# Row normalisation of the attention loop issued by GpSimd instead of VectorE, and the first o tile's split copies one step earlier

**Profiler page.** One profiled execution on the slowest core, in us unless ns is written; L12 is line 12 of the kernel. 1 busy time (PEld: TensorE's weight loads), 2 busy tenths in 40 slices (PEclk: granted clock), 3 DMA queues, 4 the chain that ended last, 5 costly groups with the idle time before them and its releaser, 6 DMA issues.

```text
span 2207.8 us, 42446 instructions
## 1 busy us (share of the span) xinstructions
PE 2118.2 (96%) x14627; PEld 1686.4 (76%) x14627; DVE 1585.9 (72%) x4020; ACT 1565.0 (71%) x3501; POOL 301.9 (14%) x659
## 2 busy tenths in 40 slices
PE   6999999689999999999999999999999999999996
PEld 5778887467777777777777777777777777777774
DVE  5887877366767676767676868686868686868675
ACT  3544443187878787878787878787878787878784
POOL 0000000110202020202020202020202020202011
PEclk9999999799999999999999999999999999999999
DMA  6444342687777777777777777777778777777761
GB/s 234 158 158 155 123 162 80 125 143 128 141 134 138 129 139 132 138 129 140 136 136 132 134 136 134 134 135 134 135 133 136 136 134 132 136 136 133 134 100 45
DMA packets 149008, 297.18 MB, mean 135 GB/s; under 512 B 14514, under 2 KB 14546, under 8 KB 148690
## 3 DMA queue, kind: packets, MB, share of 16 engines
q1 hardware_dynamic: 137490, 256.97, 62.1%
q0 software_dynamic: 11328, 37.76, 6.2%
HBM read 110.12 MB, written 50.33 MB: 73 GB/s over the span
## 4 chain that ended last, share of the span: by engine, by line
PE 68%; issue 14%; ACT 8%; DVE 7%; DMA 1%; POOL 0%; SPq 0%; DVEq 0%; ACTq 0%; POOLq 0%
PE bank L615 26%; PE bank L661 16%; PE bank L645 11%; PE bank L630 9%; ACT prob L886 4%; PE bank L535 2%; ACT probT L786 2%; DVE prob L1180 2%; PE bank L552 2%; DVE z L1145 1%; PE bank L653 1%; PE bank L587 1%; DVE st_ln L1138 1%; DMA qp<-stage_q 1%; ACT v L860 1%
## 5 line engine op out<-in xcount | busy, mean ns | idle before, releaser
L1180 DVE CUSTOM_DVE_ANT_0 prob<-bank,adj_sb 128x512 f32<-128x512 f32 x1024 | 657.8, 685 | 130.2 <-PE bank L630 128.4
L886 ACT ACTIVATE prob<-prob,neg_max 128x512 f32<-128x512 f32 x1024 | 731.6, 724 | 9.3 <-DVE neg_max L1189 5.4
L786 ACT ACTIVATE probT<-bank 128x512 f32<-128x512 f32 x824 | 455.3, 594 | 311.9 <-PE bank L661 309.5
L661 PE MATMUL bank<-ident,prob 128*128 128x128 f32 x4096 | 542.8, 275 | 9.8 <-ACT probT L786 9.7
L661 PEld LDWEIGHTS bank<-ident,prob 128*128 128x128 f32 x4096 | 465.5, 140 | 110.6 <-issue 45.3
L630 PE MATMUL bank<-kp,qp 128*128 128x512 f32 x1024 | 347.2, 420 | 9.0 <-DVE row_max L1180 8.0
L1194 DVE COPY probT<-bank 128x512 f32<-128x512 f32 x200 | 136.3, 685 | 231.7 <-PE bank L661 231.7
L645 PE MATMUL bank<-probT,v 128*32 128x256 f32 x4096 | 247.6, 382 | 7.6 <-DVE probT L1194 6.8
L630 PEld LDWEIGHTS bank<-kp,qp 128*128 128x128 f32 x1024 | 176.0, 190 | 41.3 <-DVE row_max L1180 18.7
L615 PE MATMUL bank<-xT,wkT 128*128 128x512 f32 x768 | 204.7, 403 | 1.5 <-DVE xT L959 1.5
L645 PEld LDWEIGHTS bank<-probT,v 128*32 128x32 f32 x4096 | 123.2, 109 | 108.0 <-issue 44.8
(11 more groups left out here) (112 smaller groups left out, 2088.1 us busy)
## 6 DMA issues: line engine op xcount, KB each, us to landing
kp<-stage_k SPq DMA_DIRECT2D x256, 256.0 KB, 6.7
qp<-stage_q SPq DMA_DIRECT2D x256, 256.0 KB, 8.4
x_raw<-in_x_dram SPq DMA_DIRECT2D x16, 1024.0 KB, 7.5
adj_raw<-in_adj_t_dram SPq DMA_DIRECT2D x16, 1024.0 KB, 9.6
outT_spill<-outT SPq DMA_DIRECT2D x16, 1024.0 KB, 5.1
v<-outT_spill SPq DMA_DIRECT2D x16, 1024.0 KB, 15.3
z<-in_x_dram POOLq DMA_DIRECT2D x64, 256.0 KB, 4.5
adj_sb<-in_adj_dram SPq DMA_DIRECT2D x64, 256.0 KB, 8.1
```

The source lines that it names most:

```text
L661: ins = nc.tensor.transpose(t_bank[j % 2][:, mt * P:(mt + 1) * P], prob[:, s % 2, j, mt * P:(mt + 1) * P], ident[:, :])
L786: return nc.scalar.activation(dst, src, ACT.Copy, scale=scale)
L886: nc.scalar.activation(prob[:, s % 2, j, :], prob[:, s % 2, j, :], ACT.Exp, scale=2.0, bias=neg_max[:, s % 2, j:j + 1], accum_out=row_sum[ ...
L1180: nc.vector.tensor_tensor_reduce(prob[:, s % 2, j, :], s_bank[j][:, :], adj_sb[:, t, :], 1.0, LOWEST, ALU.add, ALU.max, row_max[:, g % 2, ...
```

**Timings so far.**

| what | us |
|---|---|
| median of three runs | 2211.66 (2209.36 to 2212.46) |
| the profiled execution's own span | 2207.8 |
| TensorE busy, of the span | 2118.2 (96%) |
| VectorE busy | 1585.9 (72%) |
| ScalarE busy | 1565.0 (71%) |
| GpSimd busy | 301.9 (14%) |
| VectorE, one normalisation of a tile (L1145), 700 to 2150 us | 0.530 mean, 105 of them |
| VectorE, one low half of an o tile (L959) | 0.686 mean, 53 of them |
| ScalarE, one high half of an o tile (L786) | 0.633 mean, 54 of them |

**Reference program.**

```python
def _layernorm(x, axis=-1, eps=1e-05):
    m = jnp.mean(x, axis=axis, keepdims=True)
    v = jnp.var(x, axis=axis, keepdims=True)
    return (x - m) / jnp.sqrt(v + eps)
...
    def _L1_gnn_ref(x, spatial_encoding, edge_encoding, Wq, Wk, Wv, Wo):
        ...
        a = jnp.einsum('bhnd,bhmd->bhnm', q, k) * scale + bias
        row_nonzero = jnp.any(a != 0, axis=-1, keepdims=True)
        a = jnp.where(row_nonzero, a, -jnp.inf)
        p = jax.nn.softmax(a, axis=-1)
        p = jnp.where(jnp.isnan(p), 0.0, p)
        o = jnp.einsum('bhnm,bhmd->bhnd', p, v)
        o = o.transpose(0, 2, 1, 3).reshape(B, N, D)
        return o @ Wo.T
    x = _layernorm(x + _L0_gnn_ref(x, adj, router_w, router_b, expert_w, bn_gamma, bn_beta), axis=-1)
    x = _layernorm(x + _L1_gnn_ref(x, adj, adj, Wq, Wk, Wv, Wo), axis=-1)
    return x
```

**Change tried.** In the loop, the row tiles of both layer norms are normalised by GpSimd, in the step in which it computes their reciprocal standard deviation. VectorE's `bn_aggr` gets a wait, so that mean and deviation of two tiles back have been read before their buffer is written again. The high half of the first o tile is taken by ScalarE in step 5 instead of 6, and its low half by VectorE in step 6 instead of 7. The norms before the loop and behind it stay on VectorE.

```diff
-Y_NORMED = {s + 1: i for s, i in Y_STEPS.items()}
...
-OT_STEPS = {0: 3, 6: 0, 8: 1, 12: 2}
+OT_STEPS = {0: 3, 5: 0, 8: 1, 12: 2}
...
+            def normalise(which, b, t, rstd_sem, done_sem):
+
+                pool.wait_ge(rstd_sem, NT * b + t + 1)
+                tile = (residual_tile if which else x1_tile)(b, t)
+                nc.gpsimd.tensor_scalar(z[:, tile, :], z[:, tile, :], mv_ln[:, which, t % 2, 0:1],
+                                        rstd[:, which, t % 2, 0:1], ALU.subtract, ALU.mult).then_inc(done_sem, 1)
...
                     if s in O_ADDED and not first:
                         layer_norm_rstd(1, b - 1, O_ADDED[s], f_mv, f_eps, f_rstd)
+                        normalise(1, b - 1, O_ADDED[s], f_rstd, f_done)
                     if s in O_NORMED and not first:
                         store_out(b - 1, O_NORMED[s])
                     if s in Y_STEPS and not last:
                         layer_norm_rstd(0, b + 1, Y_STEPS[s], y_mv, y_eps, y_rstd)
+                        normalise(0, b + 1, Y_STEPS[s], y_rstd, x1_done)
...
                 wait_apart(dve, st_sem, NT * b + t + 1)
+                need(dve, done_sem, NT * b + t - 1)
                 nc.vector.bn_aggr(mv_ln[:, which, t % 2, :], st_ln[:, which, t % 2, :]).then_inc(mv_sem, 1)
...
-                    if s in O_NORMED and not first:
-                        out_norm(b - 1, O_NORMED[s])
-                    if s in Y_NORMED and not last:
-                        x1_norm(b + 1, Y_NORMED[s])
```

More of the change, by code:

```diff
@@ L1132, in _, with norm_stats @@
             layer0_over(dve)
-            def norm_stats(which, b, t, sum_sem, st_sem, mv_sem, rstd_sem):
+            def norm_stats(which, b, t, sum_sem, st_sem, mv_sem, done_sem):
                 dve.wait_ge(sum_sem, NT * b + t + 1)
@@ L1155, in x1_stats @@
             def x1_stats(b, t):
-                norm_stats(0, b, t, y_sum, y_st, y_mv, y_rstd)
+                norm_stats(0, b, t, y_sum, y_st, y_mv, x1_done)
             def x1_norm(b, t):
@@ L1222, in out_stats1 @@
             def out_stats1(b, t):
-                norm_stats(1, b, t, f_sum, f_st, f_mv, f_rstd)
+                norm_stats(1, b, t, f_sum, f_st, f_mv, f_done)
             def out_norm(b, t):
```

**Estimate beforehand.** TensorE was taken to bound the loop. Two waits shortened by 0.7 to 0.9 us a graph, times 15, give 10 to 13 us: 2211.7 less 11.5 plus 2, about 2202 us, 2194 to 2213 for 8 in 10.

**After the run.** Change in run time: +1.4%.

The kernel with the change takes 2242.36 us (median of four, 2239.55 to 2244.86) against 2212.06 us before: a ratio of 1.0143, 95% interval 1.0131 to 1.0154, so 1.4% slower, some 30 us. The profiled execution has a span of 2237.7 us.

A forecast was written before the change was run, and what follows sets the result against it.

The forecast's parts named there:

- GpSimd's tile should cost about 1.1 us, as its nearest operation does: In the loop, one normalisation of a row tile on GpSimd takes about 1.1 us, the length of its nearest operation.
- It has the room, and each tile is needed a step or more later: In the loop, GpSimd has room for the normalisations, as each tile is needed a step or more later; no size given.
- Half to all of the second wait should go too: TensorE's 5.4 us wait for ScalarE's copies: half to all goes, as VectorE loses a 0.53 us normalisation in step 8.
- The first wait should vanish: TensorE's 6.3 us wait for VectorE's copy, once a graph at step 8's product with v, vanishes; it stood 0.48 us there.
- An estimated 0.15 us a graph: ScalarE waits in step 5 for the o product, some 1.8 us of delay; cost 0.15 us a graph, 2 in all.
- the way to a slower kernel: ScalarE's 1.8 us wait in step 5 reaches TensorE by 1.5 us in 15 graphs: about 2222 us; chance of slower 0.13.
- I take no slowing from the two engines working together: VectorE's operations beside GpSimd's keep their 0.68 us, so GpSimd and VectorE working together costs nothing.

**Why the prediction was wrong.**

The change made the kernel 1.4% slower, 2242.4 against 2212.1 us, where 2202 us and a gain of 0.4% had been forecast. The main cause is that GpSimd's normalisations stand in its in-order list ahead of a small flag that VectorE waits for in step 7 of the 16 steps of a graph. The flag marks softmax rows that are empty, and what VectorE has to do next frees a PSUM bank that TensorE needs. With the change VectorE waited 44.6 us for that flag in 13 graphs, before it had no such wait, and TensorE then waited 21.0 us for VectorE. From TensorE's product with v in step 6 to that in step 8 a graph took 15.44 us in the mean instead of 13.62: 25.5 of the 30 us, in 14 graphs. With the two normalisations of step 6 put behind the flag, and nothing else changed, the kernel took 2204.9 us, a ratio of 0.9977 (0.9967 to 0.9987) to the kernel before: the whole loss was that order.

The change has a second part: ScalarE and VectorE split the first tile of the o product's input into its high and low halves one step earlier. It is called the o split here. What each part did is shown by the mean time between the starts of TensorE's products with v, over the graphs 2 to 15. Beside it stand the median time and that of the kernel before in the same series (all us):

| kernel | step 4 to 6 | step 6 to 8 | step 8 to 10 | time; kernel before |
|---|---|---|---|---|
| before | 13.85 | 13.62 | 16.54 | |
| with the change | 13.99 | 15.44 | 16.72 | 2242.4; 2212.1 |
| normalisations on GpSimd, no o split | 13.85 | 16.22 | 17.29 | 2257.4; 2209.3 |
| o split alone | 13.99 | 13.06 | 16.54 | 2204.0; 2209.3 |
| change, one normalisation behind the flag | 13.99 | 13.45 | 16.54 | 2209.4; 2209.3 |
| change, GpSimd on 256 of 512 columns | 13.99 | 13.54 | 16.54 | 2210.7; 2209.3 |
| change, both normalisations of step 6 behind the flag | 13.99 | 13.06 | 16.56 | 2204.9; 2209.1 |
| change, GpSimd on one column | 13.99 | 13.05 | 16.55 | 2204.0; 2209.1 |

**"GpSimd's tile should cost about 1.1 us, as its nearest operation does": failed.** The nearest operation by size was a two-input subtraction of broadcast rows, 1.13 us. The normalisation, with two scalar columns and two operations, takes 2.14 us for 512 columns, 1.24 for 256 and 0.39 for one. VectorE does the same in 0.530 us, so GpSimd is 4.0 times slower. The Trainium skill, "GPSIMD Engine Reference", section 8 "Key points", puts VectorE at about twice GpSimd's speed in elementwise work; by that the tile would take 2 x 0.53 = 1.06 us, an estimate that is as short as the prediction's. The trace does not agree, and it decides.

**"It has the room, and each tile is needed a step or more later": the step that failed most.** The room was read from GpSimd's mean load, 14%, and the need from the tiles alone. What stands behind the tile in the same list was not looked at: stores, loads that wait for those stores, and the flag. In the graph that was followed, GpSimd issued the output store of step 4 3.8 us later than before, as normalisations stood ahead of it. The x load of step 5 had to wait until that store had landed, and all work of steps 5 and 6 came behind it at once. Before the change GpSimd had 1.60 us left when ScalarE released the flag; now three normalisations, 6.8 us, stood between that load and the flag, and it came 3.2 us late. The length alone did not decide it: with GpSimd normalising only 256 of the 512 columns, 1.24 us an operation, the loss was gone (2210.7 us, ratio 1.0001) but VectorE still waited 17.6 us for the flag, and the gain was not there either.

**"Half to all of the second wait should go too": failed.** This is TensorE's wait for ScalarE's copies of transposed softmax tiles, which was to shrink because VectorE loses a normalisation in step 8. Over 700 to 2150 us it was 5.4 us before and 5.2 after, 0.4 us a graph in both. VectorE did come earlier to the product that ScalarE waits for: ScalarE's wait there fell. But ScalarE then stands for TensorE's v product, two exponentials and a copy later, and TensorE's wait comes only in step 9, behind that. One graph of the run with both normalisations behind the flag:

```profile
1380.15 0.60 ACT L800 ACTIVATE v<-bank 128x512 f32<-128x512 f32 x1 [0.35 <-PE bank L629]
...
1383.17 1.15 PE L675 MATMUL bank<-ident,prob 128*128 128x128 f32 x8 [0.40 <-ACT probT L800]
```

These are ScalarE's waits over 700 to 2150 us in the same run; before, the first was 14.6 us and the last 13.8.

```profile
ACT v L800 <- PE bank L629: 19.4, 26, 1.1
ACT oT L800 <- PE bank L629: 16.4, 13, 1.6
ACT oT L800 <- DVE recip L1225: 7.9, 13, 0.6
```

5.9 us saved at one place are waited for at the next by 4.8. Here TensorE itself paces the chain, and it does not get shorter when a side engine gets faster. That VectorE's normalisations are worth nothing here was shown by the run in which GpSimd normalised one column only: 2204.0 us, as with the o split alone, and the same 13.05 or 13.06 us from step 6 to step 8.

**"The first wait should vanish": right in mechanism, for one of its two reasons.** This is TensorE's wait for VectorE's copy at the product with v of step 8. The o split alone, which moves a low half of 0.69 us out of step 7, removed the 6.3 us wait entirely and took 0.56 us a graph off. The two normalisations of 1.00 us in the same step were not needed for it. That run gained 5.3 us; the prediction had 0.48 x 15 = 7.2 for this wait and 2 against it. With the whole change 3.1 us of the wait stayed, as VectorE was late by the flag.

**"An estimated 0.15 us a graph" for ScalarE's wait in step 5, and its larger form as the way to a slower kernel: the size was right, the rival wrong.** In the graph that was followed, ScalarE's next exponential started at 1371.30 us after, and 1356.13 before, 1369.35 on the scale of after: 1.95 us late, where 1.8 was forecast. The product with v started at 1373.87 against 1373.76, 0.11 us late. The mean over 14 graphs is 0.14 us, 13.99 against 13.85 from step 4 to step 6, in every kernel with the o split. The way to a slower kernel that the prediction named, 2222 us by this wait, cost no more than the 2 us that its sum had; the cause that did make it slower was not among those weighed.

**"I take no slowing from the two engines working together": right for VectorE in the main.** Its bias and maximum operation took 686 ns after and 685 before. But GpSimd's own tile became 0.5 us longer beside one VectorE operation in 11 graphs, and that VectorE operation 0.3 us longer in two others.

**What to carry to other kernels.**

Before work is moved to an engine with a low mean load, read that engine's list in the stretch where it goes: what stands behind the new work, who waits for it, and how long the engine idled just before it, and for what; here a margin of 1.60 us stood against 6.8 us of new work, and a store that was issued 3.8 us late held up the load behind it. Take the length of an operation from one with the same number of operations and scalars, not from one with the same shape. And if a busy engine is to be relieved, look first which of its instructions stands directly ahead of the one that the bottleneck waits for: one low half of 0.69 us moved by a step gave the whole gain, and eight normalisations a graph taken off VectorE gave none.

**What the runs showed of the hardware that was not expected.**

GpSimd's normalisation has two lengths. In the run without the o split it takes 2082 to 2096 ns, over 700 to 2150 us. With the change it takes 2092 in the median and up to 2627, and the long one runs beside VectorE's low half of the o tile, an operation with two inputs in SBUF; in the graph above they start at 1376.18 and 1376.22 us. Which of the two engines pays goes with the head start. In 11 graphs GpSimd began at most 0.10 us ahead of the low half: its operation took 2.59 to 2.63 us, and the low half at most 0.69, as ever. In two graphs, with low halves at 1039.44 and 1938.89 us, GpSimd began 0.32 us ahead: its operation took 2.09 us and the low half 0.99. In the first graph it began 1.52 us ahead, and neither was longer (2.10 and 0.68). The kernel before shows a long operation of another kind: GpSimd's broadcast at 1371.42 us took 1.37 us beside the low half at 1371.21, and its mean is 1131 ns before and 1047 after, when the low half no longer met it. The Trainium skill, "GPSIMD Engine Reference", section 8 "Key points", says that GpSimd shares its SBUF interfaces with VectorE and that it contends with VectorE instructions of two SBUF inputs; these rows agree.

The granted clock of TensorE fell to half for about 3.5 us behind the new gap in two graphs with the change, and in eight in the run without the o split, where the gap was 0.68 us longer a graph; from 460 to 2180 us it never fell in the kernel before. The length of the gap alone does not say when: with the change it fell behind gaps of 1.76 and 2.58 us and stayed at 1.00 behind gaps of 2.24 and 2.17 us. So a wait that repeats once in 111 us can cost more than its own length: some 2.5 us in all with the change, 10 us without the o split.
